# Set-up of a state-space loop, place of a rotary table, and order of the work in experts, norms and convolution

## What was changed

Four things. In the set-up of the state-space stage the selection table is no longer loaded: a 96x32 table `hot` is loaded and GpSimd copies it out to 96x32x128. The order of the first loads changes. The three-way split is done by VectorE alone, four instructions a half, and ScalarE keeps the first rounding, the softplus and two table loads. In the loop the parts 0 and 1 of the weight products move from its start to its last two states, and idle matmuls (`keep_busy`) are fewer. GpSimd makes the rotary table of layer 0 behind its last product of the loop, in a buffer that now exists from the start. The lists of all four engines in the mixed stage are in another order; the steps themselves are the same. The diff, with the lists cut to where the first taps are placed:

```diff
@@ -144,7 +144,7 @@
             layer_vo(nc, k, pe, vo, 6)
 
     def scalar(act):
-        if ready:
+        if ready and ready(0) == k.stage_done:
 
             act.preload_act_table_set("natural_log_exp_and_others")
         for c, (at, n) in enumerate(chunks):
@@ -191,6 +191,7 @@
     k.w_dt = k.sb("w_dt", [DT_RANK, D])
     k.avec = k.sb("avec", [P, N_ST + 2])
     k.pick = k.sb("pick", [96, 2 * N_ST, P], BF16)
+    k.hot = k.sb("hot", [96, 2 * N_ST], BF16)
 
 
 def ssm_stage(nc, k, dram, normed):
@@ -203,15 +204,15 @@
     dtu = sb("dtu", [P, SLEN])
     bc3 = sb("bc3", [96, SLEN], BF16)
     raw = sb("raw", [DT_RANK, NCH, BANK])
-    rest = sb("rest", [96, NCH, BANK])
+    rest = sb("rest", [64, NCH, BANK])
     b_rep = sb("b_rep", [P, 2, SLEN])
     dbu = sb("dbu", [P, 2, SLEN])
     h = sb("h", [P, 2, SLEN])
     hc = sb("hc", [P, 2, MAIN])
-    S = k.sems("""a_exp a_ready a_raw_mm a_raw a_dt_mm a_bc_mm a_hi a_r1 a_mid a_r2 a_lo
+    S = k.sems("""a_exp a_ready a_raw_mm a_raw a_dt_mm a_bc_mm a_hi a_split
         a_dt a_dtu a_dtu_pool a_b_mm a_b a_abar a_dbu a_c_mm a_scan a_hc
         a_y_mm a_out""")
-    loaded = (k.G["ssm_loaded"], 80)
+    loaded = (k.G["ssm_loaded"], 64)
     halves = lambda a: a.rearrange("p (b t) -> p b t", b=2)
     in_banks = lambda first: halves(k.banks[:, first * BANK:(first + 2) * BANK])[:, :, 0:HALF]
 
@@ -221,26 +222,31 @@
     def tensor(pe):
         pe.wait_ge(*loaded)
 
-        pe.wait_ge(k.G["shared_loaded"], 32)
-        for c in range(NCH):
-            at = slice(c * BANK, (c + 1) * BANK)
+        def raw_mm(c):
             pe.wait_ge(k.N["n_out"], normed + c + 1)
-            nc.tensor.matmul(bank[4 + c][0:DT_RANK, :], wx_dt[:, :], u_all[:, at], start=True,
+            nc.tensor.matmul(bank[4 + c][0:DT_RANK, :], wx_dt[:, :], u_all[:, c * BANK:(c + 1) * BANK], start=True,
                              stop=True).then_inc(S["a_raw_mm"], 1)
 
-            nc.tensor.matmul(bank[6 + c][0:96, :], wx_bc[:, :], u_all[:, at], start=True,
+        def bc_mm(c):
+            nc.tensor.matmul(bank[6 + c][0:96, :], wx_bc[:, :], u_all[:, c * BANK:(c + 1) * BANK], start=True,
                              stop=True).then_inc(S["a_bc_mm"], 1)
+
+        raw_mm(0)
+        bc_mm(0)
+        raw_mm(1)
+        bc_mm(1)
         for c in range(NCH):
 
             pe.wait_ge(S["a_raw"], c + 1)
             nc.tensor.matmul(bank[c][:, :], w_dt[:, :], raw[:, c, :], start=True, stop=True).then_inc(S["a_dt_mm"], 1)
 
-        layer_vo(nc, k, pe, 0, 2)
-        keep_busy(nc, pe, k.idle, bank[5], 20)
-        pe.wait_ge(S["a_lo"], NCH)
-        pe.wait_ge(S["a_r1"], NCH)
+        keep_busy(nc, pe, k.idle, bank[5], 9)
+        pe.wait_ge(k.G["pick_made"], 1)
+        pe.wait_ge(S["a_split"], 4 * NCH)
 
         def y_mm(n):
+            if n == 0:
+                pe.wait_ge(k.G["shared_loaded"], 32)
             pe.wait_ge(S["a_hc"], n + 1)
             for half in range(2):
                 ins = nc.tensor.matmul(bank[2 + half][:, 0:HALF], k.ident[:, :],
@@ -257,56 +263,47 @@
             ins.then_inc(S["a_b_mm"], 1)
 
         b_mm(0)
-        keep_busy(nc, pe, k.idle, bank[6], 5)
+        keep_busy(nc, pe, k.idle, bank[2], 5)
         b_mm(1)
-        keep_busy(nc, pe, k.idle, bank[6], 5)
+        keep_busy(nc, pe, k.idle, bank[2], 4)
         for n in range(N_ST):
             if n + 2 < N_ST:
                 b_mm(n + 2)
-            else:
-                pe.wait_ge(S["a_b"], N_ST)
-                keep_busy(nc, pe, k.idle, bank[4], 5)
             need(pe, S["a_hc"], n)
             for half in range(2):
                 at = PRE + half * HALF
                 ins = nc.tensor.matmul(bank[6 + half][:, 0:HALF], pick[:, N_ST + n, :], bc3[:, at:at + HALF],
                                        start=True, stop=True)
             ins.then_inc(S["a_c_mm"], 1)
-            if n == 0:
+            if n < 2:
+                keep_busy(nc, pe, k.idle, bank[2], 3)
+            if n == N_ST - 2:
+                pe.wait_ge(S["a_b"], N_ST)
+                layer_vo(nc, k, pe, 0, 4)
+            if n == N_ST - 1:
                 pe.wait_ge(k.L["vo_kept"], 1)
-                layer_vo(nc, k, pe, 1, 2)
-            if n == 1:
-                pe.wait_ge(k.L["vo_kept"], 2)
+                layer_vo(nc, k, pe, 1, 4)
             if n >= 1:
                 y_mm(n - 1)
         y_mm(N_ST - 1)
+        pe.wait_ge(k.L["vo_kept"], 2)
         keep_busy(nc, pe, k.idle, bank[4], 3)
 
     def scalar(act):
         act.wait_ge(*loaded)
         nc.scalar.activation(a_neg[:, :], avec[:, 0:N_ST], ACT.Exp).then_inc(S["a_exp"], 1)
+        act.preload_act_table_set("softplus")
         for c in range(NCH):
             act.wait_ge(S["a_raw_mm"], c + 1)
             nc.scalar.activation(raw[:, c, :], bank[4 + c][0:DT_RANK, :], ACT.Copy).then_inc(S["a_raw"], 1)
             act.wait_ge(S["a_bc_mm"], c + 1)
             nc.scalar.activation(bc3[:, c * BANK:(c + 1) * BANK], bank[6 + c][0:96, :],
                                  ACT.Copy).then_inc(S["a_hi"], 1)
-        act.preload_act_table_set("softplus")
-        for c in range(NCH):
-
-            at = slice(c * BANK, (c + 1) * BANK)
-            act.wait_ge(S["a_r1"], c + 1)
-            nc.scalar.activation(bc3[32:64, at], rest[32:64, c, :], ACT.Copy)
-            nc.scalar.activation(bc3[64:96, at], rest[64:96, c, :], ACT.Copy).then_inc(S["a_mid"], 1)
         for c in range(NCH):
             at = slice(c * BANK, (c + 1) * BANK)
             act.wait_ge(S["a_dt_mm"], c + 1)
             nc.scalar.activation(dt[:, at], bank[c][:, :], ACT.Softplus, bias=avec[:, N_ST:N_ST + 1]).then_inc(S["a_dt"], 1)
         act.preload_act_table_set("natural_log_exp_and_others")
-        for c in range(NCH):
-            at = slice(c * BANK, (c + 1) * BANK)
-            act.wait_ge(S["a_r2"], c + 1)
-            nc.scalar.activation(bc3[64:96, at], rest[64:96, c, :], ACT.Copy).then_inc(S["a_lo"], 1)
         act.wait_ge(S["a_dt"], NCH)
         act.wait_ge(S["a_ready"], 1)
 
@@ -317,15 +314,17 @@
 
         b_keep(0)
         for n in range(N_ST):
-            if n + 1 < N_ST:
+            if 0 < n < N_ST - 1:
                 b_keep(n + 1)
             for c in range(NCH):
 
                 need(act, S["a_scan"], NCH * (n - 1) + c + 1)
                 nc.scalar.activation(bank[c][:, :], dt[:, c * BANK:(c + 1) * BANK], ACT.Exp,
                                      scale=a_neg[:, n:n + 1]).then_inc(S["a_abar"], 1)
-            if n < 2:
-                layer_vo_keep(nc, k, act, n, 2)
+            if n == 0:
+                b_keep(1)
+        layer_vo_keep(nc, k, act, 0, 4)
+        layer_vo_keep(nc, k, act, 1, 4)
 
     def vector(dve):
         dve.wait_ge(S["a_exp"], 1)
@@ -333,11 +332,11 @@
         for c in range(NCH):
             at = slice(c * BANK, (c + 1) * BANK)
             dve.wait_ge(S["a_hi"], c + 1)
-            nc.vector.tensor_tensor(rest[:, c, :], bank[6 + c][0:96, :], bc3[:, at], ALU.subtract).then_inc(S["a_r1"], 1)
-        for c in range(NCH):
-            dve.wait_ge(S["a_mid"], c + 1)
-            nc.vector.tensor_tensor(rest[64:96, c, :], rest[64:96, c, :], bc3[64:96, c * BANK:(c + 1) * BANK],
-                                    ALU.subtract).then_inc(S["a_r2"], 1)
+            ch = Chain(dve, S["a_split"], 4 * c)
+            ch.link(nc.vector.tensor_tensor(rest[:, c, :], bank[6 + c][0:64, :], bc3[0:64, at], ALU.subtract))
+            ch.link(nc.vector.tensor_copy(bc3[0:64, at], rest[:, c, :]))
+            ch.link(nc.vector.tensor_tensor(rest[32:64, c, :], rest[32:64, c, :], bc3[32:64, at], ALU.subtract))
+            nc.vector.tensor_copy(bc3[32:64, at], rest[32:64, c, :]).then_inc(S["a_split"], 1)
         dve.wait_ge(S["a_dt"], NCH)
         second = slice(BANK, SLEN)
         nc.vector.tensor_tensor(dtu[:, second], dt[:, second], u_all[:, second], ALU.mult).then_inc(S["a_dtu"], 1)
@@ -384,6 +383,9 @@
             pool.wait_ge(S["a_b"], n + 1)
             need(pool, S["a_scan"], NCH * (n - 1))
             nc.gpsimd.tensor_tensor(dbu[:, n % 2, :], dtu[:, :], b_rep[:, n % 2, :], ALU.mult).then_inc(S["a_dbu"], 1)
+        pool.wait_ge(S["a_dbu"], N_ST)
+        pool.wait_ge(k.L["const_loaded"], 32)
+        rotary_table(nc, k, pool, 0)
 
     k.stage_done = (S["a_out"], 1)
     return {"tensor": tensor, "scalar": scalar, "vector": vector, "gpsimd": gpsimd}
...
         up(pe, 15, 1)
         down(pe, 14)
+        taps_turn(pe, 0, 0)
+        spread_gate(pe, 15)
+        down(pe, 15)
+        taps_turn(pe, 0, 1)
+        spread_gate(pe, 16)
         up(pe, 16, 0)
         up(pe, 16, 1)
-        down(pe, 15)
+        taps_turn(pe, 1, 0)
         up(pe, 17, 0)
+        centre(pe, 3, 1)
+        taps_turn(pe, 1, 1)
         up(pe, 17, 1)
-        spread_gate(pe, 16)
-        taps_turn(pe, 0, 0)
+        variance(pe, 3, 1)
+        spread_gate(pe, 17)
+        taps(pe, 0, 0)
+        taps(pe, 0, 1)
         down(pe, 16)
-        spread_gate(pe, 17)
```

(198 more changed lines are left out.)

188 lines of the change are left out of this document (92 added, 96 removed).

## What the kernel has to compute

```python
x = L0_attn_u                                            # 4 x 1024 x 128
x = x + _layernorm(_L0_attn_ref(_layernorm(x), ...))     # state-space scan
x = x + _layernorm(_L0_ffn_ref(_layernorm(x), ...))      # 8 experts, top 2
x = x + _layernorm(_L1_attn_ref(_layernorm(x), ...))     # dynamic convolution, 31 taps
x = x + _layernorm(_L1_ffn_ref(_layernorm(x), ...))      # 6 layers, local attention and gated ffn

# _L0_attn_ref
x_dbl = jnp.einsum('bld,ed->ble', u, W_x)
dt_raw = x_dbl[..., :dt_rank]
B_sel = x_dbl[..., dt_rank:dt_rank + N]                  # N = 16 states
C_sel = x_dbl[..., dt_rank + N:]
dt = jax.nn.softplus(jnp.einsum('blr,dr->bld', dt_raw, W_dt) + b_dt)
A_bar = jnp.exp(dt[..., None] * A)
dB_u = (dt * u)[..., None] * B_sel[:, :, None, :]
_, h = jax.lax.associative_scan(_combine, (A_bar, dB_u), axis=1)
y = jnp.einsum('bldn,bln->bld', h, C_sel)
return y + u * D_param

# _L0_ffn_ref: every expert is computed, the two of the router are weighed
h = jax.nn.gelu(jnp.einsum('eud,bsd->bseu', w_up, x) + b_up, approximate=False)
y = jnp.einsum('edu,bseu->bsed', w_down, h) + b_down

# _L1_attn_ref: softmax over 31 taps of each of 16 heads, then sum of taps times shifted x
# attn_layer of _L1_ffn_ref
q = q * cos * scale + rotate_half(q) * sin * scale
```

## Where the time went without the edit

| | before |
|---|---|
| time, median of 3 runs | 793.69 us (792.67 to 794.6) |
| time of the profiled execution | 792.39 us |
| its span on the slowest core | 790.3 us |
| PE, DVE, ACT, POOL busy | 736.4, 587.8, 625.3, 441.3 us |
| state-space stage and set-up ahead of it | up to about 84 us |
| two norms | 84 to 94 us |
| experts, norms and convolution | 94 to about 234 us |
| the six layers and the last norm | from 234 us |
| first scans of states 0 to 4 begin at | 32.13, 35.08, 38.19, 42.10, 45.15 us |
| first scan of state 15 begins at | 78.38 us |

### Profiler output for the unedited kernel

One profiled execution on the slowest core, in us unless ns is written; L12 is line 12 of the kernel. 1 busy time (PEld: TensorE's weight loads), 2 busy tenths in 40 slices (PEclk: granted clock), 3 DMA queues, 4 the chain that ended last, 5 costly groups with the idle time before them and its releaser, 6 DMA issues.

```text
span 790.3 us, 16673 instructions; the slowest of 8 cores (787.0 to 790.3 us)
## 1 busy us (share of the span) xinstructions
PE 736.4 (93%) x5962; PEld 534.9 (68%) x5962; DVE 587.8 (74%) x1021; ACT 625.3 (79%) x1197; POOL 441.3 (56%) x273
## 2 busy tenths in 40 slices
PE   7767899998887799999999999999999999999986
PEld 2333578786653477777777777777777777777864
DVE  1599342557849888888888888888888888888442
ACT  3877666787455589889899988998998889899873
POOL 0477011158867875666865576666656686655410
PEclk9999999999999999999999999999999999999999
DMA  7840100000540010002100130012000200000000
GB/s 206 298 142 1 53 1 1 1 2 28 187 161 7 2 54 2 2 7 85 53 2 2 57 87 2 2 54 89 2 2 1 83 2 2 1 2 2 2 2 17
DMA packets 13974, 33.64 MB, mean 43 GB/s; under 512 B 3244, under 2 KB 5836, under 8 KB 12260
## 3 DMA queue, kind: packets, MB, share of 16 engines
q1 hardware_dynamic: 13892, 32.57, 12.9%
HBM read 28.04 MB, written 4.52 MB: 41 GB/s over the span
## 4 chain that ended last, share of the span: by engine, by line
PE 72%; issue 8%; POOL 7%; DVE 6%; ACT 5%; DMA 1%; SPq 1%; DVEq 0%; POOLq 0%; ACTq 0%
PE banks L1864 13%; PE banks L1631 13%; PE banks L1776 7%; PE banks L1842 7%; PE banks L1726 6%; PE banks L1925 5%; PE banks L492 4%; PE banks L514 4%; DVE h L356 3%; PE banks L1827 3%; POOL tap_acc L835 3%; PE banks L1956 2%; POOL qk_rot L1691 1%; DMA pick<-in_pick 1%; POOL qk_rot L1684 1%
## 5 line engine op out<-in xcount | busy, mean ns | idle before, releaser
L1811 POOL TENSOR_TENSOR prob<-prob,row_inv 128x1024 f32<-128x1024 f32 x30 | 57.1, 1903 | 160.0 <-DVE row_inv L1806 160.0
L1684 POOL TENSOR_TENSOR qk_rot<-qk_rot,rot_b 128x1024 f32<-128x1024 f32 x60 | 142.1, 2368 | 4.6 <-DVE rot_b L1678 4.6
L1691 POOL TENSOR_TENSOR qk_rot<-qk_rot,rnorm 128x1024 f32<-128x1024 f32 x60 | 114.2, 1904 | 27.6 <-ACT rnorm L1655 27.6
L1864 PEld LDWEIGHTS banks<-y_t,w_vo 128*128 128x128 f32 x960 | 118.0, 191 | 16.1 <-issue 13.5
L1864 PE MATMUL banks<-y_t,w_vo 128*128 128x128 f32 x960 | 127.8, 277 | 0.8 <-ACT y_t L1597 0.5
L1631 PE MATMUL banks<-w_qk,x_a 128*128 128x512 f32 x240 | 122.6, 614 | 4.3 <-DVE rot_b L1678 4.2
L1677 DVE TENSOR_TENSOR qk_rot<-banks,rot 128x512 f32<-128x512 f32 x120 | 82.9, 691 | 24.7 <-ACT qk_sq L1637 21.4
L1637 ACT ACTIVATE qk_sq<-banks 128x512 f32<-128x512 f32 x120 | 71.6, 597 | 26.9 <-PE banks L1631 25.7
L1678 DVE TENSOR_TENSOR rot_b<-banks,rot 128x512 f32<-128x512 f32 x120 | 81.5, 680 | 0.0
L1930 ACT ACT_TABLE_LOAD x60 | 77.0, 1283 | 1.1
L1726 PE MATMUL banks<-ident,qk_rot 128*128 128x128 f32 x480 | 73.7, 278 | 3.4 <-issue 2.1
(11 more groups left out here) (194 smaller groups left out, 1444.0 us busy)
## 6 DMA issues: line engine op xcount, KB each, us to landing
w_qk<-in_w_qk SPq DMA_DIRECT2D x6, 1024.0 KB, 5.8
vo_mem<-vo_out SPq DMA_DIRECT2D x8, 512.0 KB, 3.7
w_vo<-vo_mem SPq DMA_DIRECT2D x4, 1024.0 KB, 5.4
wv_t<-in_wv_t SPq DMA_DIRECT2D x12, 256.0 KB, 2.8
w_o<-in_w_o SPq DMA_DIRECT2D x12, 256.0 KB, 4.6
w_up<-in_w_up SPq DMA_DIRECT2D x1, 2048.0 KB
w_dn<-in_w_dn SPq DMA_DIRECT2D x1, 2048.0 KB
w<-in_w SPq DMA_DIRECT2D x6, 341.0 KB, 3.7
```

The source lines that it names most:

```text
L1684: nc.gpsimd.tensor_tensor(both, both, rot_b[:, side * INNER:(side + 1) * INNER], ALU.add).then_inc(S["rope%d" % side], 1)
L1691: nc.gpsimd.tensor_tensor(heads, heads, rnorm[:, u, side * HEADS:(side + 1) * HEADS].unsqueeze(2).broadcast_to([P, HEADS, DH]), ALU.mult). ...
L1864: ins = nc.tensor.matmul(out_bank(u, 6)[:, 0:BLK], w_vo[:, layer % 2, HP * r + hp, :], y_t[:, i, :], start=(i == 0), stop=(i == HEADS - 1))
```

## Forecast, written ahead of the run

Bounds: a serial set-up chain, then TensorE until about 170 us and GpSimd additions from 172.85. Set-up and loop 8 us, rotary table 0.9 and mixed-stage order 2.5 make 11.4 us: 782.3 us, range 778.5 to 787.0.

## Measured

Run time stayed within half a per cent, down by 0.33%.

The changed kernel takes 791.01 us (median of 13 runs) where the kernel before takes 793.02 us (13 runs beside it). The ratio is 0.9967, 95% interval 0.9951 to 0.9982: faster, by 0.33% and not by the 1.4% that were forecast. One of the 13 executions of each kernel took about 7% longer, in the changed one with four cores at a granted clock of 0.88 to 0.90; the ratios leave such executions out and the medians don't. The profiled execution took 791.95 us; its slowest core is core 6 with a span of 790.0 us.

The account below looks back on a forecast made before the run.

Parts of the forecast that it names:

- the new order of the mixed stage: Experts, norms and convolution: first taps sooner and gathers between additions were to gain 2.5 us, the least certain term.
- The set-up: State-space set-up, one serial chain: projection near 11.5 us, split done near 20 to 21, first scan near 24.6; 7.5 us gained.
- The loop: State-space loop: moving two weight products from the first scan steps to the end gains 0.9 us and loses about 0.4.
- to the loop's end, where TensorE and ScalarE have room: End of the state-space loop: the two moved weight products find room there, at a loss of about 0.4 us.
- the product in the first scan steps costs 0.9 us: First scan steps of the loop: one step took 3.9 us in place of 3.0, so moving the products returns 0.9 us.
- The rotary table: Start of the layers: taking the table away gains 0.9 us, not the multiply's 2.9, as VectorE also needs the first square.
- the first taps come about 4 us sooner: Mixed stage: the new order asks for the first taps two expert steps, about 4 us of matmuls, sooner.
- additions on GpSimd bound the stretch behind them: Mixed stage from 172.85 us: GpSimd additions set the pace, 26.52 of 30 us busy; TensorE is full until about 170.
- the forecast's strongest rival: Expert stage: TensorE starved behind table loads and gathers, about 13 us over 24 steps, time near 798 us; slower given 0.03.

## Looking back

### Why the prediction was wrong

The main cause: the new order of the mixed stage, forecast to give 2.5 us, cost 6.0 us by the medians, and 4.6 us by the ratios to the kernel before in each series. With the old order put back alone and all else changed, the kernel takes 785.05 us in place of 791.01. It costs because it puts the products of the layers' weights closer together than their loads can follow. With the loads of six of these parts left out (the products then reuse weights that are already there), the new order takes 785.19 us and its stage is 3.6 us shorter; with the old order, leaving them out changes the stage by 0.04 us (785.01 us). The forecast was 782.3 us.

The set-up, point by point. The forecast said that the projection starts near 11.5 us instead of 13.81, that the split ends near 20 to 21 and the first scan comes near 24.6, 7.5 us sooner. On the slowest core the projection started at 11.51, the split ended at 19.89 and the first scan came at 24.39; on the mean of the cores it came 6.92 us sooner. This step held. One reading in it is off without harm: at 26.56 us the last copies of the old split begin, and they end at 27.70, from which the 4.4 us to the first scan are counted.

The loop. The forecast moved two weight products from its first steps to its end, 0.9 us gained and 0.4 lost. The loop became 2.2 us longer instead (53.90 against 51.71 us, mean of the cores), and with the old loop put back alone it takes 51.24 us and the kernel 786.89. Two steps failed. The one is "to the loop's end, where TensorE and ScalarE have room". Room there was: at full clock the products cost 0.5 us at the end, near the forecast. But the idle matmuls that had filled it were gone. On five of eight cores the granted clock of TensorE had fallen to 0.50, which is 1.2 GHz, the first product took 2.08 us instead of 1.16, and it stood in the queue ahead of the sums over the states, which end the stage. On these cores it is 8.5 us from the first scan of the last state to the stage's output, where it had been 5.4. With five idle matmuls ahead of the product (on the old order of the mixed stage) it takes 1.16 us on all cores, that stretch is 5.9 us, and the longest loop falls from 55.18 to 52.72 us.

The other step that failed is that the product in the first scan steps costs 0.9 us, since one step took 3.9 us in place of 3.0. With the old loop put back, the product stands there again, and three cores take 3.05 us for this step, the others 3.8 to 4.0. The sums over the states behind it took 1.24 us on one of the three, at a granted clock of 1.00, and 2.26 us on one of the others, at 0.72. The step was long by the clock, so moving the product didn't shorten it: in the changed kernel it takes 3.2 us on two cores and 4.3 to 4.9 on six, behind a wait of TensorE of 2.6 us. No run took the idle matmuls behind that wait away, or filled the wait, so what would shorten this step isn't shown.

The rotary table. Forecast 0.9 us; projection to first rotary product fell from 2.71 to 1.77 us wherever the clock was full, 0.94 us. This step held. In the changed kernel the mean is 2.13 us, since on five of eight cores the first projection itself begins at the lower clock.

The order of the mixed stage. The forecast said that the first taps come about 4 us sooner, and that additions on GpSimd bound the stretch behind them. The first came true: counted from the router's matmul, the first addition starts at 74.4 us instead of 78.4, so up to there the stage wasn't starved either, which was the forecast's strongest rival. Without the loads the new order reaches the ready input of the layers 1.5 us sooner than the old one (137.64 against 139.14 us), so a gain of the forecast's kind was there, somewhat smaller. The step that failed is to sum the stage by TensorE's matmuls and GpSimd's additions and to leave the DMA queue out. The weight products share two buffers, and each load waits for the product two before it. On the core that is the slowest after the change, the products 4 to 7 now start within 13.3 us instead of 19.8. The load for product 7 took 6.3 us to land, where the median of such loads had been 4.0 us before, and went out between two stores of 512 KB; TensorE waited 2.7 us, ScalarE 4.5 us for stores, and the additions behind them starved (GpSimd busy 19.80 of 30 us, 25.76 before). On every core ScalarE waits for the stores, 5.5 us in the mean; with the old order no core waits for these stores or loads at all. Without the six loads the wait for the stores is 2.2 us in the mean, and the stage 3.6 us shorter. How much of it is TensorE's wait for the load and how much ScalarE's wait for the store was not separated.

All these loads and stores are issued from SyncE, and packed closer, the six loads of this kind took a median of 6.2 us to land instead of 4.0 (3.9 with the old order put back). The Trainium skill says on the page DMA: Bandwidth & Descriptors, section Queues, rings and completion order, that on each DMA engine the descriptors of one issuing engine's ring are consumed in order. No run here shows that order itself.

The end of the mixed stage was not in the forecast at all. The last weight product had stood between the matmuls of the last two norms; the new order puts it ahead of both. TensorE then comes to the idle matmuls ahead of the layers at half clock (granted clock 0.50), they take 3.19 us instead of 1.67 on the slowest core, and the projection starts 2.26 us behind its input instead of 0.4; on seven of eight cores it starts 1.4 to 2.3 us behind. With this one product put back the projection starts 0.4 us behind its input on all eight cores, and the kernel takes 789.09 us, 1.9 us less by the medians and 1.1 by the ratios, whose intervals overlap. Matmuls meant to keep the clock up hold up the work if they start at the lower clock.

The Trainium skill has the pattern on the page TensorE: Matmul & The Clock Gate, section HAM oscillation — how this bites in real kernels: a wait for a transfer lets the clock fall, and the work behind the wait starts cold. The trace agrees: TensorE had a granted clock of 1.00 ahead of the wait of 2.70 us for the load and of 0.50 behind it, and the product there took 2.08 us instead of 1.16.

Last, the forecast took one core's terms for the time. The time is that of the slowest of eight. Over 12 executions of the changed kernel the mean of all cores' spans is 785.1 us and the mean of the slowest 788.8: whether TensorE falls to 1.2 GHz at each of these places differs from core to core and run to run, and one of eight usually draws a bad lot. With the old order of the mixed stage put back the eight cores lie within 2.2 to 3.2 us, in place of 4.7 to 8.1. So a loss that strikes by chance weighs more in the time than in the mean: over all these executions the mean of the spans falls by 3.8 us and the slowest by 5.8.

### What to carry to other kernels

Before moving a step that consumes a loaded buffer, write down for each buffer when its load can be issued (the last reader before it) and how long the loads and stores of that stretch take to land; an order that is shorter by engine times can be longer by this. Idle matmuls and small products that fill gaps are part of the schedule: where one is taken away ahead of work on the critical chain, read the duration of that work on all cores, since the one core that falls to half clock sets the time. And a gain that several cores show but the slowest doesn't is a hint to a loss that strikes by chance.

### What was not expected of the hardware

The same program, in the same execution, ran the same sixteen matmuls in 1.16 us on three cores and in 2.08 us on five, with the same instructions ahead of them. Over the 12 executions single cores of the changed kernel had spans from 780.5 us (mean granted clock 0.995) to 790.0 (0.982). Leaving out the loads of six parts, 512 KB each, on every core changed the stage by 0.04 us in one order of the work and by 3.6 us in another.
